# Order of VectorE's work per expert tile, and the place where the remainders of the weights are made

### Which function is being tuned?

```python
# graph layer, on xn = layernorm(x)
A = s_out[:, :, None] * adj * s_in[:, None, :]      # s = rsqrt of row and column sums
pre = xn @ W_self + ((I - A) @ xn) @ W_neigh
x = x + softplus(pre)
# experts, on xf = layernorm(x), 8192 tokens
logits = xf @ Wg + bg + bias
topk_vals, topk_idx = top_k(logits, 2); topk_w = softmax(topk_vals)
h = relu(einsum('td,edh->teh', xf, W1) + b1)        # 128 -> 256
y = einsum('teh,ehd->ted', h, W2) + b2              # 256 -> 128
x = x + sum over the two experts of topk_w * y
```

### Which lines change?

In VectorE's work for a tile, `hl` moves from behind the two sums to between them; the number load and the copies stay last. In the first stage, the remainder of the first layer's weights moves to the last step but one, ahead of the choice of graph 14, and that of the second layer to the last step, ahead of the choice of graph 15. Both stood behind the choice of graph 15. The instructions and their sizes are the same.

```diff
+            def rest_of_weights(layer):
+                dve.wait_ge(act_c, layer + 1)
+                whole = (w1f[:], w2f[:].rearrange("p e c d -> p e (c d)"))[layer]
+                made(dve.scalar_tensor_tensor(out=w_all[:, :, 2 * layer + 1, :], in0=whole, scalar=scale_f[:, layer:layer + 1],
+                                              in1=w_all[:, :, 2 * layer, :], op0=ALU.mult, op1=ALU.subtract), False)
+
             def graphs(g0, g1, g2, g3, g4):
...
                 if g2:
                     z_out(g2)
                     weave(combine(g2))
+                if g3 and not g1:
+                    rest_of_weights(g3.n - (B - 2))
                 weave(g3 and choose(g3), g0 and normalise(g0))
...
-                if i == B + 2:
-
-                    dve.wait_ge(act_c, 2)
-                    made(dve.scalar_tensor_tensor(out=w_all[:, :, 1, :], in0=w1f[:],
-                                                  scalar=scale_f[:, 0:1], in1=w_all[:, :, 0, :], op0=ALU.mult, op1=ALU.subtract), False)
-                    made(dve.scalar_tensor_tensor(out=w_all[:, :, 3, :], in0=w2f[:].rearrange("p e c d -> p e (c d)"),
-                                                  scalar=scale_f[:, 1:2], in1=w_all[:, :, 2, :],
-                                                  op0=ALU.mult, op1=ALU.subtract), False)
-                    assert count[0] == DVE_ALL
-
             pipeline(dve, B, 5, graphs, between=between)
+            assert count[0] == DVE_ALL
...
             def tiles(g0, g1, g2, g3, g4):
                 if g4:
                     first_expert(g4)
-                    second_expert(g4)
                 if g2:
                     rest_h(g2)
+                if g4:
+                    second_expert(g4)
                 if g0:
                     place_weights(g0)
```

### Where does the old version spend its time?

The page is one execution under the profiler, slowest core; times in us unless marked ns, Lnnn a source line. Parts: engine busy times, 40 slices in busy tenths (PEclk is TensorE's granted clock), DMA queues, the critical chain, the costliest instruction groups (busy, mean ns, idle before and its releaser), DMA issues.

```text
span 542.0 us, 13807 instructions
## 1 busy us (share of the span) xinstructions
PE 400.4 (74%) x3753; PEld 323.7 (60%) x3753; DVE 420.3 (78%) x1572; ACT 339.6 (63%) x856; POOL 280.5 (52%) x459
## 2 busy tenths in 40 slices
PE   2876756966777697678659743159899999999991
PEld 2534554764465476446437632158888888888881
DVE  2568779777977977797797665839999999999992
ACT  4634755555666565666564632049888888888880
POOL 6304355664575465557546663405555555555552
PEclk9998768668857866885877665559999999999997
DMA  7913034414413332342301111044555433332300
GB/s 243 329 40 117 24 130 120 142 55 135 138 63 132 116 113 82 128 143 69 120 25 60 41 39 41 34 136 133 163 163 179 136 106 108 112 99 76 75 19 1
DMA packets 51157, 56.74 MB, mean 105 GB/s; under 512 B 5905, under 2 KB 39339, under 8 KB 51126
## 3 DMA queue, kind: packets, MB, share of 16 engines
q1 hardware_dynamic: 45110, 43.67, 27.0%
q0 software_dynamic: 6016, 12.74, 6.8%
HBM read 39.80 MB, written 18.41 MB: 107 GB/s over the span
## 4 chain that ended last, share of the span: by engine, by line
DVE 44%; PE 19%; issue 18%; DVEq 9%; ACT 3%; DMA 2%; POOL 2%; SPq 0%; POOLq 0%; ACTq 0%
DVEq L348 8%; PE bank_g L1088 6%; PE bank_l L1105 5%; DVE ya L1015 4%; DVE w_two L1030 3%; DVE ky L852 3%; PE bank_x L1096 3%; DVE yo L1022 3%; DVE u_rows L763 2%; DVE hl L1009 2%; DVE z_t L790 2%; DVE st L814 2%; ACT x_t L644 2%; DVE st L744 2%; DVE w_two L1028 1%
## 5 line engine op out<-in xcount | busy, mean ns | idle before, releaser
L559 POOL DMA_INDIRECT out_dram<-yo,rows_in x92 | 94.5, 1027 | 87.8 <-DVE yo L1022 68.3
L708 ACT ACTIVATE w_two<-w_all 128x768 f16 x92 | 77.7, 845 | 0.4 <-issue 0.2
L532 POOL DMA_INDIRECT sorted_rows<-pay,slot x64 | 63.6, 994 | 27.2 <-issue 14.6
L1088 PE MATMUL bank_g<-w_neigh_s,z_t 128*128 128x128 f32 x128 | 32.4, 434 | 58.5 <-DVE z_t L790 58.5
L703 ACT ACTIVATE hh<-bank_a 128x512 f16<-128x512 f32 x92 | 54.9, 597 | 24.0 <-PE bank_a L1207 23.7
L1205 PE MATMUL bank_a<-xt,w_two 128*128 128x128 f16 x368 | 67.7, 222 | 1.3 <-ACT w_two L708 1.3
L1009 DVE SCALAR_TENSOR_TENSOR hl<-bank_a,hh 128x512 f16<-128x512 f32 x92 | 62.6, 681 | 7.6 <-ACT hh L703 7.6
L1206 PE MATMUL bank_a<-xt,w_two 128*128 128x128 f16 x368 | 67.7, 222 | 0.0
L1207 PE MATMUL bank_a<-xt,w_two 128*128 128x128 f16 x368 | 67.7, 221 | 0.0
L1088 PEld LDWEIGHTS bank_g<-w_neigh_s,z_t 128*128 128x128 f32 x128 | 27.7, 319 | 63.0 <-DVE z_t L790 63.0
L1073 PE MATMUL bank_z<-adj_t,sxn 128*128 128x512 f32 x128 | 64.6, 652 | 0.0
(11 more groups left out here) (234 smaller groups left out, 1360.3 us busy)
## 6 DMA issues: line engine op xcount, KB each, us to landing
adj_s<-in_adj_dram SPq DMA_DIRECT2D x16, 1024.0 KB, 6.8
rows_in<-sorted_rows SPq DMA_DIRECT2D x92, 130.0 KB, 2.1
x_s<-in_x_dram SPq DMA_DIRECT2D x16, 256.0 KB, 3.0
xr_s<-in_x_dram SPq DMA_DIRECT2D x16, 256.0 KB, 2.8
sorted_rows<-blank_rows SPq DMA_DIRECT2D x29, 130.0 KB
out_dram<-yo,rows_in POOLq DMA_INDIRECT x92
w1f<-in_L_ffn_W_dram SPq DMA_DIRECT2D x1, 1024.0 KB
sorted_rows<-pay,slot POOLq DMA_INDIRECT x64, 2.5
```

The costliest lines, as they stand in the source:

```text
L532: pool.indirect_dma_start(sorted_rows[:, :], bass.IndirectOffsetOnAxis(ap=slot[g.par][:, t:t + 1], axis=0), pay[g.par][:, t, :], None).the ...
L559: pool.indirect_dma_start(out_rows, bass.IndirectOffsetOnAxis(ap=rows_in[:, n % RING, TOKEN:TOKEN + 1].bitcast(I32), axis=0), yo[n % U][:] ...
L708: act.activation(w_two[g.out][:, 1, 0:ACT_PARTS].rearrange("p i h -> p (i h)"), w_all[:, bass.ds(e, 1), 0:ACT_PARTS, :].rearrange("p e i h ...
L1088: last_mm = pe.matmul(bank_g[:, t * D:(t + 1) * D], z_t[g.par][:, 0, t * P:(t + 1) * P], w_neigh_s[:], start=True, stop=True)
```

### How fast was the old version?

| what | value |
|---|---|
| median of 3 runs | 543.52 us (541.25 to 548.22) |
| profiled execution | 543.75 us, its span 542.0 us |
| VectorE busy | 420.3 us (78%) |
| TensorE busy | 400.4 us (74%) |
| ScalarE busy | 339.6 us (63%) |
| chain that ended last, by line | DVEq L348 (the load of expert numbers) 8%, DVE ya 4%, DVE w_two L1030 3%, DVE yo 3%, DVE hl 2% |
| ScalarE copy of weights, L708 | 92 times 845 ns, 0.4 us idle before all of them |
| second remainder, L951 | 2.35 us, from 340.88 us |
| first row of a tile on TensorE | at 356.91 us |

### Faster or slower?

Run time went down by 1.1%.

The changed kernel took a median of 539.79 us, the kernel before 546.38 us, over six executions each. The ratio is 0.9893, 95% interval 0.9845 to 0.9941: faster by 1.1%, about 5.8 us. The forecast was 11.5 us. Some executions of any of these kernels are over 1.5% longer than its fastest, and the ratios here leave them out while the medians don't, so a ratio isn't exactly the quotient of the medians. The profiled execution of the changed kernel took 541.06 us, its span 539.3 us.

What follows compares the result with a forecast made beforehand. The prediction took VectorE to bound the kernel from 357 us on. From 543.5 us it subtracted 8 us for the tiles and 3.5 us for the tail of the graphs, giving 532 us, range 525 to 540.

Steps and rivals of the forecast that it cites:

- VectorE bounds the tile stage, and hl covers the wait between the sums: Tiles, from 357 us on: VectorE idles only before yo; hl between the sums covers this, at best 0.18 us per tile.
- The load is hidden under hl today, and will expose half of the 0.18 us: Tiles, ahead of the copy: hl's 0.68 us hide the number load; after the move the copy starts at about 1.23 us.
- 92 tiles gain alike: Tile stage: each of the 92 tiles gains 0.09 us, 8 us in all.
- The tail gains 3.5 us: Tail of the graphs: 4.6 - 1.1 = 3.5 us; second remainder free in 5.45 us idle, first pushes the choice by 1.1.
- The rival, that the load starts only as yo executes and makes the tile slower: Tiles: load reached at 0.87 us, copy at about 1.4, 7 us lost, 547 us; slower by over 2% had chance 0.05.

### Why was the prediction wrong?

The direction was right, the size half. 11.5 us were forecast (8 in the tiles, 3.5 in the tail of the graphs) and 5.8 measured. The median, 539.79 us, lies just inside the range of 525 to 540. The sum also started at 543.5 us, where the kernel before took 546.38 over six executions.

**The main cause.** In a tile, the copy of the weights waits for VectorE's sequencer to load the expert numbers, and this load stands behind the wait for ya's result. It held the copy before the change already: the load ended 1.18 us after ya's start and the copy came 0.14 us later, at 1.32, in every one of 54 tiles within 0.01 us; with a load of 0.63 us instead of 0.53 it came at 1.42. So covering the wait between the two sums, worth 0.18 us per tile at best, brought only the 0.03 us by which the load begins sooner: the copy went from 1.32 to 1.29 us after ya, and the period, from one ya to the next, from 1.80 to 1.77 us. What shows it is a kernel that loads the numbers ahead of that wait, with four PSUM banks instead of two for the second layer's results, so that TensorE need not wait for a later yo. It took 536.31 us (ratio 0.9806) and its period fell to 1.69 us. With four banks alone the kernel took 540.00 us and the period stayed at 1.77.

**Step by step:**

- VectorE bounds the tile stage, and hl covers the wait between the sums: right as far as it goes. The yo that started 0.45 us after ya for want of its result now comes back to back behind hl, and with only hl moved the kernel had ratio 0.9933 (0.9888 to 0.9977).
- The load is hidden under hl today, and will expose half of the 0.18 us: this step failed. The load wasn't hidden. Two limits stood together: hl allowed the copy at 1.31 us after ya (it started at 0.72, and in the new order the instruction behind hl starts 0.59 us after it), the load at 1.32. The forecast let the load run from yo's end on; its main part, 0.53 us long, began 0.65 us after ya, while yo still ran to 0.80. And it let the copy start as the load ends, at about 1.23 us, with nothing for the 0.14 us that pass on the sequencer and in issue between the two. Of the 0.09 us per tile that were forecast, 0.03 came: a third of the term.
- 92 tiles gain alike: not shown. The later 56 periods sum to 100.7 us against 102.1 before. They give 1.4 us where 8 were forecast for all. In the first 32 the median period fell too, from 1.82 to 1.78 us, but some periods there take 1.9 to 2.8 us, and the sums don't separate the two orders: 61.5 us before and 59.4 with only the remainders moved, against 59.2 after, 59.9 with only hl moved and 60.0 with both remainders in the last wait. Even with four banks and the load ahead of the wait, where the median period there was 1.70 us, the sum was 59.5. What holds this sum was argued, not tried: SyncE issues blank rows there between its loads of tiles, and the chain of the changed kernel runs through SyncE's queue in that stretch.
- The tail gains 3.5 us: mis-sized, 1.65 in the profiles (37.25 us before, 35.6 after, from the copy of graph 13's logits to VectorE's last w). The cost of the first remainder's 2.35 us against 1.26 us of idle time was forecast as 1.1 us, and the choice behind it did come 0.99 us later. Left out were 1.26 us more, by which the choice and what follows it grew: its small operations waited for GpSimd, whose scatter had taken 3.01 instead of 0.96 us during the remainder. Left out too were 0.62 us at the end, where the last placing now meets a wait for TensorE's count (0.53 us idle) that the remainders had covered. The two remainders had taken 4.52 us in their old place, and 4.52 - 0.99 - 1.26 - 0.62 = 1.65. With both remainders in the 5.45 us of idle time ahead of graph 15's choice the tail took 33.7 us, and the kernel 538.03 us (ratio 0.9834).
- The rival, that the load starts only as yo executes and makes the tile slower: didn't happen. In the changed kernel yo started 0.85 us after ya. With four banks, where the chain shows the load and yo starts at 0.86, it began 0.51 us after ya, while hl was executing.

One term stood in no sum. From the last ya to the end of the span the kernel before took 10.84 us and the one with only the remainders moved 10.88, but the changed kernel and the one with only hl moved took 11.33: the new order costs about 0.5 us there. Why wasn't tried.

So the profiles show 1.65 us from the tail and 1.4 from the later tiles, less 0.5 at the end, some 2.6 us. The timed gain of 5.8 us has an interval of about 3.2 to 8.5. The 2.3 us by which the first 32 periods differ between these two executions would bring the sum to 4.9, but they aren't shown to come from the change, and what else the timed gain holds stays open.

The Trainium skill bears on the collision. Its page "SBUF — State Buffer", section "SBUF: two separate sides", says that VectorE and GpSimd share a pair of ports as an exclusive lock, which a VectorE instruction with two SBUF inputs takes against a GpSimd instruction that reads SBUF, and that the loser is blocked for the whole instruction. The traces fit this where two additions of GpSimd were running: VectorE's operations of usually 0.19 us took 1.83 and 1.26 us and ended with them. The first of them had begun 0.49 us ahead of the addition, while the long scatter still ran. That the port is the reason wasn't tested apart. For the scatter the traces show that it went with the remainder's place in every kernel, and ended some 0.84 us after the remainder.

### What carries over to other kernels?

When a wait between two instructions is filled, look at what the same engine's sequencer does after that wait: register loads and addresses can be a second limit that stands right beside the first, and the time from their end to the instruction that uses them (0.14 us here) belongs in the sum. The chain of the kernel before shows whether that instruction is already held by the load. Idle time is worth filling where the work fits as a whole: the last wait here had 5.45 us and took both remainders of 2.35, while 1.26 us for one of them cost its excess and a collision besides. A chain that names an engine when two limits lie close together isn't a verdict; in the changed kernel it named TensorE, and freeing TensorE of its wait changed nothing until the sequencer's load was moved too.

### What did the runs show of the hardware?

- The sequencer of VectorE runs ahead of the engine: the load of the numbers ran for 0.54 us while hl and then yo executed, though it stands behind yo in the program, and began 0.51 us after ya, 0.35 us before yo started. The instruction that uses the numbers started 0.14 or 0.15 us after the load's end in 54 tiles of the kernel before. A load ahead of an instruction delays its issue in turn: with the load before yo, the chain has yo behind the load's 0.53 us, and with two result banks the gain was gone (546.00 us, ratio 0.9978).
- A VectorE instruction of 2.33 us with two SBUF inputs went with a GpSimd scatter of 3.01 us, where the others of that graph took 0.96 to 1.01. In five kernels with this overlap the scatter took 2.29 to 3.01 us and ended 0.83 or 0.84 us after VectorE's instruction. With the instruction elsewhere, the same scatter took 0.96 us.
